# A projection stage of a gated cross-attention kernel: operands laid out turned on the host, stage reordered

## Chip, cores and metric

One NeuronCore of a Trainium2 chip runs the kernel. The metric is the device time of one execution in microseconds; the kernel before takes 779.61 us (median of 3 runs, 779.47 to 779.71).

## The reference

Eight batches of 512 tokens with 256 features pass through a gated cross-attention and a gated low-rank feed-forward layer, all in fp32:

```python
q = split_heads(_layernorm(x) @ Wq.T + bq)      # 16 heads of 16
k = split_heads(ctx_1024 @ Wk.T + bk)
v = split_heads(ctx_1024 @ Wv.T + bv)
scores = einsum('bhqd,bhkd->bhqk', q, k) / sqrt(16) + relative_bias
scores = where(key_padding_mask, scores, -inf)
out = softmax(scores) @ v                       # heads joined
x = x + tanh(g_xattn) * (out @ Wo.T + bo)
P = _layernorm(x) @ U1
x = x + tanh(g_ffn) * (gelu(P @ V1 + b1) @ U2 @ V2 + b2)
```

## The kernel before

Each engine runs a program of its own, in the order written; semaphores tie them. There are three stages: projection (to about 115 us), attention over 128 (head, batch) pairs, and output projection with feed-forward (from about 605 us). fp32 products are made of three matmuls each: an operand is split into a rounded high part (`_h`, fp32r) and the remainder (`_l`), and high x high, high x low and low x high are summed in PSUM.

**Projection of batch b.** TensorE turns the 512 x 256 context (`turn_tokens`, eight 128 x 128 transposes) into PSUM banks 0 and 1; ScalarE rounds it into `cT_h` (`ctx_parts`, L535) and VectorE subtracts for `cT_l` (`ctx_parts`, L692). x goes the same way over banks 2 and 3 (`x_parts`), but first it is normalised: VectorE makes the statistics (L698, L703), GpSimd takes the root of the variance (`reciprocal_root`, L422 and L424), VectorE subtracts the mean and scales (`normalise`, L709, four tiles). `mv` and `rstd` are single buffers. TensorE then makes V (`project_values`, `by_tokens`), K (`by_width`, banks 4 and 5) and Q (banks 6 and 7). VectorE copies V out (`copy_values`, L734).

**Splitting Q and K.** Each (z = 0 for Q, 1 for K) is written as three bf16 pieces in `parts`. ScalarE evicts PSUM twice, once as bf16 (L581) and once as fp32 into `zf` (L584), in `high_part`; VectorE subtracts in `rest` (L727); ScalarE rounds the remainder to the second piece (`middle_part`, L535); GpSimd subtracts for the third (`low_part`, L429). SP stores the three pieces to DRAM (L331) and, when batches 0 to 5 are stored, reloads them stacked by head (`load_stacks`, L288 and L292), on which the first scores wait (`stack_early`). Batches 6 and 7 follow the same way later.

**Order.** VectorE, batch by batch: `ctx_parts(b+1)`, `statistics(b+2)`, `rest(1, b)`, `x_parts(b+1)`, `copy_values(b+1)`, `rest(0, b)`, `normalise(b+2)`. ScalarE: `ctx_parts(b+1)`, `high_part(1, b)`, `x_parts(b+1)`, `high_part(0, b)`, `middle_part(1, b)`, `middle_part(0, b)`. GpSimd: `reciprocal_root(b+2)`, `low_part(1, b)`, `low_part(0, b)`. TensorE: K(b), turn context b+1, Q(b), turn x b+1, V(b+1). After batch 7's key projection TensorE and VectorE interleave the first scores (`scores`, `bias_scores`, L978 and L776) with what is left. Weights are turned at the start by TensorE (`turn_weight`), and GpSimd widens the mask row and clears buffers (L436 to L445). The batches run in pairs in hardware loops (`turns`).

Of the kernel before, what the change touches and what calls it, by code (L numbers as in the profile page):

```python
# [49 lines left out]
def flamingo_kernel(nc, x, ctx_in, mask, g_xattn, g_ffn, rel_bias, Wq, bq, Wk, bk, Wv, bv, Wo, bo,  # L50
# [16 lines left out]
    with ExitStack() as ctx:  # L67
# [61 lines left out]
        with ExitStack() as phase:  # L129
            x_in = sb("x_in", [P, 2, TT, D], stack=phase)  # L130
            c_in = sb("c_in", [P, 2, TT, D], stack=phase)
            xT_h = sb("xT_h", [P, J, S], F32R, stack=phase)
# [4 lines left out]
            parts = sb("parts", [P, 2, 2, 3 * J, S], BF16, stack=phase)
            w_raw = sb("w_raw", [P, 4, J, D], stack=phase)
        with ExitStack() as phase:
            p_sb = sb("p_sb", [P, 2 * GROUP, TT, S], stack=phase)  # L140
            t_sb = sb("t_sb", [P, 2, TT, S], stack=phase)
# [19 lines left out]
        wt_done = sem("wt_done")  # L161
# [21 lines left out]
        qk_copied = [sem("q_copied"), sem("k_copied")]  # L183
# [50 lines left out]
        c_v = ctx_in.rearrange("b (t p) d -> b p t d", p=P)  # L234
# [40 lines left out]
        def _(sp):  # L275
# [42 lines left out]
            def project(i, last):  # L318
                if last:
# [80 lines left out]
        def _(pool):  # L400
# [5 lines left out]
            for s in (*qk_copied, *split_done):  # L406
                pool.sem_inc(s, 1)
# [24 lines left out]
            reciprocal_root(0, moments, rstd[:, :], mv[:, :, 1], var_eps, rstd_done)  # L432
# [5 lines left out]
            reciprocal_root(1, moments, rstd[:, :], mv[:, :, 1], var_eps, rstd_done)  # L438
# [8 lines left out]

            def project(i, last):
                for u in range(2):
                    b = 2 * i + u  # L450
                    if not last:
                        reciprocal_root(b + 2, moments, rstd[:, :], mv[:, :, 1], var_eps, rstd_done)
                    if not (last and u == 1):
                        low_part(1, b, u)
                        low_part(0, b, u)
# [19 lines left out]
            turns(pool, B // 2, project)  # L475
# [38 lines left out]
            reciprocal_root(0, moments3, rstd[:, :], mv[:, :, 1], var_eps3, rstd3)  # L514
# [18 lines left out]
        def _(act):  # L533
# [10 lines left out]
            def turn_high(w):  # L544
# [53 lines left out]
            def project(i, left):  # L598
                for u in range(2):
                    b, more = 2 * i + u, u < 2 * left + 1  # L600
                    if more:
                        ctx_parts(b + 1)
# [565 lines left out]
```

## Time and profile before

| | us |
|---|---|
| median of 3 runs | 779.61 |
| profiled execution | 777.79 |
| its span | 776.0 |
| TensorE busy | 709.0 (91%) |
| VectorE busy | 564.6 (73%) |
| ScalarE busy | 546.8 (70%) |
| GpSimd busy | 405.7 (52%) |

The span runs from the first instruction to the last; the execution's own time has 1.8 us around it. Busy time averages over stages with different limits: in the slices of the projection stage VectorE is at 8 or 9 tenths and TensorE at 8 or 9, in attention TensorE alone is at 9. Start times in timelines are microseconds from the span's start. Rows of the same instruction in succession are merged (x2, x4), and the time is then that from the first start to the last end.

### The profile page before, as it was taken

The numbers are of one execution on the slowest core, as the hardware profiler recorded it, in microseconds if no ns is written. First come the engines' busy times: TensorE is split into PE (matmuls) and PEld (weight loads), VectorE is DVE, ScalarE is ACT, GpSimd is POOL, SyncE is SP. The second block draws the span as 40 slices with busy tenths as digits, with TensorE's granted clock in tenths as the row PEclk, the third lists the DMA queues.
The fourth block names the chain that finished last, engine by engine and source line by source line (L and its number), as shares of the span: only waits on it lengthen the run. The fifth ranks groups of instructions, "written<-read, shape, count | busy, mean of one in ns | idle before, by whom it ended". The sixth has DMA issues, their size and how long they took to land.

```text
span 776.0 us, 13863 instructions
## 1 busy us (share of the span) xinstructions
PE 709.0 (91%) x4750; PEld 459.6 (59%) x4750; DVE 564.6 (73%) x1427; ACT 546.8 (70%) x722; POOL 405.7 (52%) x380
## 2 busy tenths in 40 slices
PE   6799867899999999999999999999999558988996
PEld 6688755466566655666556665666656345555552
DVE  4999968587787778778778777877877275666541
ACT  2477667688888888888888888888888134545433
POOL 2556555465566656656556655655655153434410
PEclk9999989999999999999999999999999789999999
DMA  6566574561551551642642633524610312222201
GB/s 196 171 228 205 189 199 144 120 144 42 115 141 31 130 131 27 143 112 43 148 104 47 150 89 62 147 69 86 146 44 10 116 56 86 82 81 81 81 27 54
DMA packets 54607, 83.00 MB, mean 107 GB/s; under 512 B 8625, under 2 KB 38865, under 8 KB 51666
## 3 DMA queue, kind: packets, MB, share of 16 engines
q1 hardware_dynamic: 46866, 74.89, 37.0%
q10 hardware_dynamic: 7680, 7.34, 3.0%
q8 instruction: 33, 0.54, 0.3%
q14 instruction: 28, 0.23, 0.1%
HBM read 61.22 MB, written 20.97 MB: 106 GB/s over the span
## 4 chain that ended last, share of the span: by engine, by line
PE 75%; DVE 9%; ACT 5%; DMA 5%; issue 3%; POOL 2%; SPq 1%; ACTq 0%; DVEq 0%; POOLq 0%
PE ps L1023 28%; PE ps L978 16%; PE ps L1036 15%; PE ps L930 6%; PE ps L1098 4%; ACT hT L678 3%; PE ps L1091 3%; DMA k_st<-qk_parts_dram 2%; DVE zf L727 2%; PE ps L1133 2%; DVE x_in L709 2%; PE ps L1081 1%; DVE stats L698 1%; DMA qk_parts_dram<-parts 1%; DMA c_in<-in_ctx_dram 1%
## 5 line engine op out<-in xcount | busy, mean ns | idle before, releaser
L776 DVE CUSTOM_DVE_ANT_0 t_sb<-ps,bias_sb 128x512 f32<-128x512 f32 x512 | 335.1, 685 | 109.7 <-PE ps L978 109.2
L463 POOL TENSOR_TENSOR t_sb<-mx,t_sb 128x512 f32<-128x512 f32 x256 | 261.0, 1041 | 180.1 <-DVE mx L776 180.1
L625 ACT ACTIVATE p_sb<-ps 128x1024 f32<-128x1024 f32 x256 | 258.8, 1011 | 24.7 <-PE ps L1023 24.7
L1023 PE MATMUL ps<-ident,t_sb 128*128 128x128 f32 x2048 | 267.0, 273 | 0.5 <-ACT t_sb L594 0.3
L1023 PEld LDWEIGHTS ps<-ident,t_sb 128*128 128x128 f32 x2048 | 237.6, 141 | 22.0 <-issue 2.7
L594 ACT ACTIVATE t_sb<-t_sb,mx 128x512 f32<-128x512 f32 x256 | 180.0, 715 | 58.3 <-DVE mx L776 58.3
L978 PE MATMUL ps<-k_st,q_st 97*128 97x512 bf16 x512 | 176.5, 385 | 11.5 <-DMA k_st<-qk_parts_dram 7.8
L1036 PE MATMUL ps<-p_sb,v_win 128*32 128x512 f32 x1024 | 136.3, 607 | 0.6 <-ACT p_sb L625 0.6
L978 PEld LDWEIGHTS ps<-k_st,q_st 97*128 97x128 bf16 x512 | 49.5, 98 | 124.1 <-DVE mx L776 112.1
L678 ACT ACTIVATE hT<-ps,b_col 128x512 f32<-128x512 f32 x64 | 40.5, 684 | 39.7 <-PE ps L1091 39.7
L422 POOL TENSOR_TENSOR rstd<-mv,eps_pow 128x4 f32<-128x4 f32 x16 | 8.7, 545 | 96.7 <-DVE mv L703 96.7
L1036 PEld LDWEIGHTS ps<-p_sb,v_win 128*32 128x32 f32 x1024 | 20.7, 108 | 51.3 <-issue 50.9
L1098 PE MATMUL ps<-hT,u_sb 128*64 128x512 f32 x128 | 34.5, 618 | 14.7 <-ACT hT L678 14.7
L429 POOL TENSOR_TENSOR parts<-zf,parts 128x1024 bf16<-128x1024 f32 x14 | 33.9, 2433 | 17.8 <-ACT parts L535 17.8
L776 DVE DVE_READ_ACCUMULATOR2_ANT mx<- 128x1 f32 x512 | 42.6, 83 | 0.0
L709 DVE TENSOR_SCALAR xn<-x,mv,rstd 128x256 f32<-128x256 f32 x32 | 25.0, 840 | 11.3 <-POOL rstd L424 11.3
L930 PE MATMUL ps<-wT_h,n_h 128*128 128x256 f32 x64 | 20.6, 322 | 12.5 <-DVE n_l L692 8.8
L471 POOL TENSOR_TENSOR o_turned<-o_turned,o_recip 128x256 f32<-128x256 f32 x32 | 19.9, 621 | 21.9 <-DVE o_recip L821 21.9
L709 DVE TENSOR_SCALAR x_in<-x_in,mv,rstd 128x256 f32<-128x256 f32 x32 | 30.0, 996 | 1.3 <-POOL rstd L424 1.3
L1091 PE MATMUL ps<-pT,v_h 128*128 128x512 f32 x64 | 27.9, 437 | 2.8 <-DVE pT L692 2.8
L507 POOL TENSOR_TENSOR x<-x,row_b 128x1024 f32<-128x1024 f32 x8 | 24.4, 3048 | 8.8 <-DVE xn L709 8.8
L535 ACT ACTIVATE parts<-zf 128x1024 bf16<-128x1024 f32 x16 | 17.2, 1076 | 14.9 <-DVE zf L727 14.9
(97 smaller groups left out, 814.4 us busy)
## 6 DMA issues: line engine op xcount, KB each, us to landing
bias_sb<-xattn_relative_bias_dram SPq DMA_DIRECT2D x16, 1024.0 KB, 6.3
qk_parts_dram<-parts SPq DMA_DIRECT2D x16, 768.0 KB, 4.3
q_st<-qk_parts_dram SPq DMA_DIRECT2D x15, 384.0 KB, 7.7
k_st<-qk_parts_dram SPq DMA_DIRECT2D x15, 384.0 KB, 9.8
x_in<-in_x_dram ACTq DMA_DIRECT2D x8, 512.0 KB, 5.3
values_dram<-o_sb SPq DMA_DIRECT2D x128, 32.0 KB, 1.7
n_in<-values_dram SPq DMA_DIRECT2D x8, 512.0 KB, 4.1
x<-in_x_dram SPq DMA_DIRECT2D x8, 512.0 KB, 5.0
```

Of the source, the lines that this page charges most:

```text
L463: ins = nc.gpsimd.tensor_tensor(t_sb[:, s % 2, t, :], mx[:, s % 2, t:t + 1].broadcast_to([P, S]), t_sb[:, s % 2, t, :], ALU.subtract)
L594: ins = nc.scalar.activation(t_sb[:, s % 2, t, :], t_sb[:, s % 2, t, :], ACT.Identity, bias=mx[:, s % 2, t:t + 1], scale=-1.0)
L625: nc.scalar.activation(p_sb[:, s % (2 * GROUP), 2 * p:2 * p + 2, :], ps[:, 2 + 2 * p:4 + 2 * p, :], ACT.Exp, scale=-1.0).then_inc(exp_done, 1)
L678: nc.scalar.activation(hT[:, f, :], ps[:, 4 + f % FF_BANKS, :], ACT.Gelu_apprx_tanh, bias=b1_col[:, f:f + 1]).then_inc(gelu_done, 1)
L709: ins = nc.vector.tensor_scalar(dst[:, t, :], src[:, t, :], mv[:, t, 0:1], rstd[:, t:t + 1], ALU.subtract, ALU.mult)
L776: nc.vector.tensor_tensor_reduce(out=t_sb[:, s % 2, t, :], in0=ps[:, t % 2, :], in1=bias_sb[:, u, t, :], scale=1.0, scalar=LOWEST, op0=ALU ...
L930: ins = nc.tensor.matmul(dst, a, b, start=(n == 0), stop=(n == len(terms) - 1))
L978: nc.tensor.matmul(ps[:, t % 2, :], q_st[0:MROW + 1, u, lo:lo + P], k_st[0:MROW + 1, u, b * S:(b + 1) * S], start=True, stop=True).then_in ...
L1023: ins = nc.tensor.transpose(ps[:, 2 + k, t * P:(t + 1) * P], t_sb[:, w, t, k * P:(k + 1) * P], ident[:, :])
L1036: ins = nc.tensor.matmul(ps[VW * g:VW * (g + 1), bank, :], v_win[:, h, (first + g) * TT + t, :], p_sb[:, (s - t + g) % (2 * GROUP), t, :], ...
L1091: ins = nc.tensor.matmul(ps[:, 4 + f % FF_BANKS, :], v1[:, f * P:(f + 1) * P], pT[:, :], start=(n == 0), stop=(n == 1))
L1098: ins = nc.tensor.matmul(ps[RANK * k:RANK * (k + 1), 7, :], u2_sb[:, f + k, :], hT[:, f + k, :], start=(f == 0), stop=(f == FJ - 2))
```

## The change

The host hands over the context as (batch, feature, token) and the four attention weights transposed. TensorE turns neither; ScalarE rounds and VectorE subtracts straight from the loaded tiles in SBUF. Wq carries the factor SCALE, so that the eviction of Q needs none. `normalise` moves to ScalarE as activation with scale `rstd` and bias `shift` = -mean x rstd, which VectorE makes in `shift_by_mean`. The fp32 eviction into `zf` is gone: `rest` adds the bias and subtracts the bf16 piece straight from PSUM, two instructions of 512 columns. `rstd`, `shift`, `cT_h` and `cT_l` have two buffers. All loops of the stage are written out, and the order on each engine is new; `middle_part(0, b-1)` and `rest(0, b-1)` move into batch b. The bodies of `project` removed on each engine are those printed above and are left out here:

```diff
+            for b in range(B - 1):
+                if b + 2 < B:
+                    reciprocal_root(b + 2, moments, var_eps, rstd_done)
+                low_part(1, b, b % 2)
+                low_part(0, b, b % 2)
...
-            def turn_high(w):
-                act.wait_ge(wt_done, w + 1)
+            def weight_high(w):
                 n = WEIGHT_ORDER[w]
-                copy(wT_h[:, n].rearrange("p j d -> p (j d)"), ps[:, 4 + w, :]).then_inc(wt_high, 1)
+                act.wait_ge(weights_in[n], 16)
+                nc.scalar.activation(wT_h[:, n], w_raw[:, n], ACT.Identity, scale=SCALE if n == 0 else 1.0).then_inc(wt_high, 1)
...
             def ctx_parts(b):
-                act.wait_ge(ctx_turned, b + 1)
-                copy(cT_h[:, :, :], ps[:, 0:2, :]).then_inc(ctx_high, 1)
+                act.wait_ge(c_loaded[b % 2], 16 * (b // 2 + 1))
+                if b >= 2:
+                    act.wait_ge(qk_done[1], b - 1)
+                copy(cT_h[:, b % 2], c_in[:, b % 2]).then_inc(ctx_high, 1)
             def x_parts(b):
                 act.wait_ge(x_turned, b + 1)
+                if b:
+                    act.wait_ge(qk_done[0], b)
                 copy(xT_h[:, :, :], ps[:, 2:4, :]).then_inc(x_high, 1)
...
+            def load_ctx(b):
+                act.wait_ge(ctx_low, b - 1)
+                act.dma_start(c_in[:, b % 2], c_v[b]).then_inc(c_loaded[b % 2], 16)
+            def load_x(b):
+                act.dma_start(x_in[:, b % 2], x_v[b]).then_inc(x_loaded[b % 2], 16)
+            def normalise(b):
+                u = b % 2
+                act.wait_ge(shift_done, b + 1)
+                for t in range(TT):
+                    ins = nc.scalar.activation(x_in[:, u, t], x_in[:, u, t], ACT.Identity, bias=shift[:, u, t:t + 1], scale=rstd[:, u, t:t + 1])
+                ins.then_inc(xn_done, 1)
+            def high_part(z, b):
+                bank, u = (6, 4)[z], b % 2
                 act.wait_ge(qk_done[z], b + 1)
-                act.wait_ge(parts_stored[z][u], 16 * (i + 1))
+                act.wait_ge(parts_stored[z][u], 16 * (b // 2 + 1))
                 for j in range(J):
-                    nc.scalar.activation(parts[:, z, u, j, :], ps[:, bank + j, :], ACT.Identity, bias=qk_b[:, z, j:j + 1], scale=scale)
-                act.wait_ge(split_done[z], b + 1)
-                for j in range(J):
-                    ins = nc.scalar.activation(zf[:, z, j, :], ps[:, bank + j, :], ACT.Identity, bias=qk_b[:, z, j:j + 1], scale=scale)
-                ins.then_inc(qk_copied[z], 1)
+                    ins = nc.scalar.activation(parts[:, z, u, j, :], ps[:, bank + j, :], ACT.Identity, bias=qk_b[:, z, j:j + 1])
+                ins.then_inc(qk_high[z], 1)
...
+            weight_high(0)
+            ctx_parts(0)
+            normalise(0)
+            weight_high(1)
+            weight_high(2)
+            for b in range(B):
+                x_parts(b)
+                if b + 2 < B:
+                    load_x(b + 2)
+                if b:
+                    middle_part(0, b - 1, (b - 1) % 2)
+                if b + 1 < B:
+                    ctx_parts(b + 1)
+                    normalise(b + 1)
+                if b == 0:
+                    weight_high(3)
+                    act.wait_ge(bq_scaled, 1)
+                high_part(1, b)
+                if b + 2 < B:
+                    load_ctx(b + 2)
+                if b == B - 1:
+                    for t in range(2, TT):
+                        lower(0, 0, t)
+                high_part(0, b)
+                if b < B - 1:
+                    middle_part(1, b, b % 2)
...
+            def shift_by_mean(b):
+                u = b % 2
+                dve.wait_ge(rstd_done, b + 1)
+                nc.vector.scalar_tensor_tensor(out=shift[:, u, :], in0=mv[:, :, 0], scalar=-1.0, in1=rstd[:, u, :],
+                                               op0=ALU.mult, op1=ALU.mult).then_inc(shift_done, 1)
+            def weight_low(w):
                 dve.wait_ge(wt_high, w + 1)
                 n = WEIGHT_ORDER[w]
-                less(wT_l[:, n].rearrange("p j d -> p (j d)"), ps[:, 4 + w, :], wT_h[:, n].rearrange("p j d -> p (j d)")).then_inc(wt_low, 1)
+                if n == 0:
+                    nc.vector.scalar_tensor_tensor(out=wT_l[:, n], in0=w_raw[:, n], scalar=SCALE, in1=wT_h[:, n].bitcast(F32),
+                                                   op0=ALU.mult, op1=ALU.subtract).then_inc(wt_low, 1)
+                else:
+                    less(wT_l[:, n], w_raw[:, n], wT_h[:, n]).then_inc(wt_low, 1)
             def ctx_parts(b):
                 dve.wait_ge(ctx_high, b + 1)
-                less(cT_l[:, :, :], ps[:, 0:2, :], cT_h[:, :, :]).then_inc(ctx_low, 1)
+                less(cT_l[:, b % 2], c_in[:, b % 2], cT_h[:, b % 2]).then_inc(ctx_low, 1)
             def x_parts(b):
                 dve.wait_ge(x_high, b + 1)
                 less(xT_l[:, :, :], ps[:, 2:4, :], xT_h[:, :, :]).then_inc(x_low, 1)
             def rest(z, b, u):
-                dve.wait_ge(qk_copied[z], b + 2)
-                nc.vector.tensor_tensor(zf[:, z], zf[:, z], parts[:, z, u, 0:J, :], ALU.subtract).then_inc(rest_done[z], 1)
+                bank = (6, 4)[z]
+                dve.wait_ge(qk_high[z], b + 1)
+                dve.wait_ge(split_done[z], b + 1)
+                for j in range(J):
+                    ins = nc.vector.scalar_tensor_tensor(out=zf[:, z, j, :], in0=ps[:, bank + j, :], scalar=qk_b[:, z, j:j + 1],
+                                                         in1=parts[:, z, u, j, :], op0=ALU.add, op1=ALU.subtract)
+                ins.then_inc(rest_done[z], 1)
...
+            statistics_x(0)
+            weight_low(0)
+            shift_by_mean(0)
             ctx_parts(0)
+            weight_low(1)
+            weight_low(2)
+            statistics_x(1)
             dve.wait_ge(biases_in, 48)
             nc.vector.tensor_scalar(qk_b[:, 0, :], qk_b[:, 0, :], SCALE, None, ALU.mult).then_inc(bq_scaled, 1)
...
+            for b in range(B):
+                u, more = b % 2, b + 1 < B
+                if more:
+                    shift_by_mean(b + 1)
+                x_parts(b)
+                if b:
+                    rest(0, b - 1, 1 - u)
+                if more:
+                    ctx_parts(b + 1)
+                copy_values(b)
+                if b == 0:
+                    weight_low(3)
+                if not more:
+                    for t in range(TT):
+                        bias_scores(0, 0, t)
+                rest(1, b, u)
+                if b + 2 < B:
+                    statistics_x(b + 2)
+            for t in range(TT):
+                bias_scores(0, 1, t)
...
             def project_values(b):
                 pe.wait_ge(ctx_low, b + 1)
+                pe.wait_ge(wt_low, 1)
+                if b:
+                    pe.wait_ge(v_copied, b)
+                by_tokens(0, cT_h[:, b % 2], cT_l[:, b % 2], 2).then_inc(v_done, 1)
+            def turn_queries(b):
+                pe.wait_ge(xn_done, b + 1)
+                if b:
+                    pe.wait_ge(x_low, b)
+                turn_tokens(x_in[:, b % 2], 2).then_inc(x_turned, 1)
...
+            for b in range(B):
+                if b:
+                    turn_queries(b)
+                project_values(b)
+                if not b:
+                    turn_queries(b)
+                    pe.wait_ge(wt_low, 3)
+                if b:
+                    pe.wait_ge(rest_done[1], b)
+                by_width(4, 1, cT_h[:, b % 2], cT_l[:, b % 2]).then_inc(qk_done[1], 1)
+                pe.wait_ge(x_low, b + 1)
+                if b:
+                    pe.wait_ge(rest_done[0], b)
+                if b + 1 < B:
+                    by_width(6, 0, xT_h, xT_l).then_inc(qk_done[0], 1)
...
-            pe.wait_ge(qk_copied[1], B + 1)
+            pe.wait_ge(rest_done[1], B)
...
+    laid = dict(inputs)
+    laid["ctx_1024"] = _np.asarray(inputs["ctx_1024"]).transpose(0, 2, 1)
+    for w in ("Wq", "Wk", "Wv", "Wo"):
+        laid["L0_xattn_" + w] = _np.asarray(inputs["L0_xattn_" + w]).T
```

## Rows read from the trace of the kernel before

**Rows 1.** Windows: busy us of each engine over two batches (instructions), granted clock, DMA share.

```profile
56.80:80.20 23.40, 21.08 (x129) 18.04 (x128) 22.36 (x38) 17.02 (x24) 13.75 (x8) 1.00 0.73 233
```

**Rows 2.** Timeline of VectorE (DVE), projection stage: start, us, instruction, tiles, count [idle before].

```profile
35.05 1.19 DVE L727 TENSOR_TENSOR zf<-zf,parts 128x1024 f32<-128x1024 f32 x1
...
50.62 5.05 DVE L709 TENSOR_SCALAR x_in<-x_in,mv,rstd 128x256 f32<-128x256 f32 x4
...
56.73 1.39 DVE L698 BATCH_NORM_STATS2 stats<-x_in 128x6 f32<-128x256 f32 x4
58.26 0.38 DVE L703 BATCH_NORM_AGGREGATE mv<-stats 128x2 f32<-128x6 f32 x4
...
59.67 1.22 DVE L692 TENSOR_TENSOR xT_l<-ps,xT_h 128x1024 fp32r<-128x1024 f32 x1
60.80 1.28 DVE L734 TENSOR_TENSOR v_all<-ps,bv_row 128x512 f32 x2
62.00 2.44 DVE L727 TENSOR_TENSOR zf<-zf,parts 128x1024 f32<-128x1024 f32 x1
...
92.85 1.20 DVE L727 TENSOR_TENSOR zf<-zf,parts 128x1024 f32<-128x1024 f32 x1
```

**Rows 3.** The chain that ended last, in order of time, about the handover to attention.

```profile
99.48 2.19 POOL parts L429
...
120.14 0.98 DVE zf L727
```

**Rows 4.** Timeline of GpSimd (POOL) beside the row at 62.00.

```profile
61.22 2.15 POOL L429 TENSOR_TENSOR parts<-zf,parts 128x1024 bf16<-128x1024 f32 x1 [0.32 <-ACT parts L535]
```

**Rows 5.** Timeline of GpSimd (POOL), last stage: root, then its next instruction.

```profile
658.61 0.20 POOL L422 TENSOR_TENSOR rstd<-mv,eps_pow 128x4 f32<-128x4 f32 x1 [9.72 <-DVE mv L703]
658.89 1.02 POOL L424 TENSOR_TENSOR rstd<-rstd,eps_pow 128x4 f32<-128x4 f32 x1
659.88 2.38 POOL L486 TENSOR_TENSOR x<-x,row_b 128x1024 f32<-128x1024 f32 x1
```

**Rows 6.** Timeline of VectorE (DVE), the same moment.

```profile
660.01 3.36 DVE L709 TENSOR_SCALAR xn<-x,mv,rstd 128x256 f32<-128x256 f32 x4 [1.48 <-POOL rstd L424]
```

**Rows 7.** Timeline of GpSimd (POOL), start of the kernel.

```profile
15.78 3.74 POOL L436 TENSOR_SCALAR k_st<-o_sb 1x4096 bf16<-1x4096 uint8 x1 [0.18 <-POOL rstd L424]
...
26.11 3.51 POOL L440 MEMSET q_st<- 1x4096 bf16 x1
29.67 2.02 POOL L443 MEMSET v_win<- 128x1024 f32 x2
```

**Rows 8.** Timeline of VectorE (DVE), start of the kernel.

```profile
26.09 6.07 DVE L709 TENSOR_SCALAR x_in<-x_in,mv,rstd 128x256 f32<-128x256 f32 x4 [0.37 <-POOL rstd L424]
```

**Rows 9.** Groups of instructions of VectorE (DVE): count | busy us, mean ns | idle before.

```profile
L899 DVE SCALAR_TENSOR_TENSOR y_out<-ps,gates,x 128x512 f32<-128x512 f32 x16 | 11.3, 743 | 12.8 <-PE ps L1133 12.8
...
L759 DVE TENSOR_SCALAR qk_b<-qk_b 128x2 f32<-128x2 f32 x1 | 0.2, 158 | 0.0
```

**Rows 10.** Timeline of ScalarE (ACT), projection stage.

```profile
60.06 1.08 ACT L535 ACTIVATE parts<-zf 128x1024 bf16<-128x1024 f32 x1
...
65.44 1.01 ACT L535 ACTIVATE cT_h<-ps 128x1024 fp32r<-128x1024 f32 x1
66.35 1.25 ACT L581 ACTIVATE parts<-ps,qk_b 128x512 bf16<-128x512 f32 x2
```

**Rows 11.** DMA issues at 1.74 to 1.80: count, KB each, us to landing.

```profile
x_in<-in_x_dram ACTq DMA_DIRECT2D x1, 512.0 KB, 9.4
```

**Rows 12.** Timeline of TensorE (PE), projection stage.

```profile
32.21 1.10 PE L923 MATMUL ps<-ident,x_in 128*128 128x128 f32 x8 [3.39 <-DVE x_in L709]
...
40.59 1.04 PE L923 MATMUL ps<-ident,c_in 128*128 128x128 f32 x8
```

**Rows 13.** Groups of instructions of the whole kernel, from the page.

```profile
L978 PE MATMUL ps<-k_st,q_st 97*128 97x512 bf16 x512 | 176.5, 385 | 11.5 <-DMA k_st<-qk_parts_dram 7.8
```

**Rows 14.** Windows, as in rows 1, right after the idle stretch.

```profile
33.80:37.10 3.30, 3.30 (x18) 3.30 (x17) 3.15 (x9) 3.30 (x6) 1.81 (x2) 0.52 0.48 167
```

More of the change, by code:

```diff
@@ L446, in _ @@
             pool.wait_ge(win_zero, 3)
[L448 to L455, printed above, removed]
             def take_values(h, u):
@@ L596, in lower @@
                     ins.then_inc(lowered_act, 1)
[L598 to L602, printed above, removed]
-                    if u + 1 < 2 * left:
-                        load_ctx(b + 3, 1 - u)
-                    high_part(1, b, i, u)
-                    if more:
-                        x_parts(b + 1)
-                    if u + 1 < 2 * left:
-                        load_x(b + 3, 1 - u)
-                    if not more:
-                        for t in range(2, TT):
-                            lower(0, 0, t)
-                    high_part(0, b, i, u)
-                    if more:
-                        middle_part(1, b, u)
-                        middle_part(0, b, u)
-            turns_left(act, B // 2, project)
+            weight_high(0)
[24 more added lines that the diff above has]
+                    middle_part(1, b, b % 2)
             def exponentials(i, s, p, free=True):
@@ L777, in bias_scores @@
                                                scalar=LOWEST, op0=ALU.add, op1=ALU.max, accum_out=mx[:, s % 2, t:t + 1]).then_inc(biased, 1)
-            def project(i, last):
-                for u in range(2):
-                    b, more = 2 * i + u, not (last and u == 1)
-                    if more:
-                        ctx_parts(b + 1)
-                    if not last:
-                        statistics(b + 2, x_in[:, u], x_loaded[u], 16 * (i + 2), half_stats, moments)
-                    if more:
-                        rest(1, b, u)
-                        x_parts(b + 1)
-                        copy_values(b + 1)
-                    else:
-                        for t in range(TT):
-                            bias_scores(0, 0, t)
-                        rest(1, b, u)
-                        for t in range(TT):
-                            bias_scores(0, 1, t)
-                    rest(0, b, u)
-                    if not more:
-                        for s, z in ((2, 1), (3, 0)):
-                            for t in range(TT):
-                                bias_scores(0, s, t)
-                            dve.wait_ge(middle_done[z], B)
-                            nc.vector.tensor_tensor(parts[:, z, u, 2 * J:3 * J, :], zf[:, z], parts[:, z, u, J:2 * J, :],
-                                                    ALU.subtract).then_inc(split_done[z], 1)
-                    if not last:
-                        normalise(b + 2, x_in[:, u], x_in[:, u], rstd_done, xn_done)
@@ L810, in _ @@
+            for t in range(TT):
+                bias_scores(0, 1, t)
+            rest(0, B - 1, 1)
+            for s, z in ((2, 1), (3, 0)):
+                for t in range(TT):
+                    bias_scores(0, s, t)
+                dve.wait_ge(middle_done[z], B)
+                nc.vector.tensor_tensor(parts[:, z, 1, 2 * J:3 * J, :], zf[:, z], parts[:, z, 1, J:2 * J, :],
+                                        ALU.subtract).then_inc(split_done[z], 1)
             for s in range(4, AHEAD_S + 1):
```

159 lines of the change are left out of this document (43 added, 116 removed).

## The prediction

> **What bounds the kernel now.** The change touches only the projection stage, the first 115 us or so of the 776.0 us span, so I read that stage: first the busy times by stretch, then VectorE's timeline, then GpSimd's and ScalarE's beside it. Over two batches, 56.80 to 80.20, VectorE is busy 22.36 of 23.40 us, TensorE 21.08, ScalarE 17.02, GpSimd 13.75 [rows 1]. VectorE sets the pace. The mark I use is the start of `rest(1, b)` (L727) on VectorE: 35.05 for b = 0 and 92.85 for b = 5 [rows 2], so a batch takes 57.80 / 5 = 11.56 us. What attention waits for is the last piece of batch 5, `low_part(0, 5)` on GpSimd, which ends at 99.48 + 2.19 = 101.67 [rows 3]: then SP stores it, reloads six batches of stacks and the scores begin. That handover is the same code after the change, so the shift of this one end is the shift of all that follows. Before, it lies 101.67 - 92.85 = 8.82 us behind the start of `rest(1, 5)`.
>
> Two rows must be read with care. The `zf` subtraction at 62.00 took 2.44 us where its sisters take 1.20 [rows 2], and GpSimd's `low_part` ran from 61.22 to 63.37 [rows 4]: 63.37 + 1.07 is 64.44, just where the row ends. So a VectorE subtraction with both inputs in SBUF stands still until GpSimd's instruction is over. The `normalise` at 50.62 took 5.05 us for four small instructions for the same reason [rows 2].
>
> **What the change takes away.** Per batch VectorE loses `normalise` (up to 5.05 us for four), TensorE eight transposes (1.04 us) [rows 2, 12], ScalarE two pairs of `zf` evictions (1.25 us a pair, as for the pair at 66.35) [rows 10] and gains four scalings. By engine sums VectorE would need 1.9 (statistics) + 0.1 + 1.1 + 1.3 + 1.1 + 1.2 + 1.3 = 8.0 us, ScalarE about 7.6, TensorE 21.08 / 2 - 1.04 = 9.5. Sums are not what decides here, because the new order hangs the engines in a ring.
>
> **The ring.** On VectorE one batch is now `shift(b+1)`, `x_parts(b)`, `rest(0, b-1)`, `ctx_parts(b+1)`, `copy_values(b)`, `rest(1, b)`, `statistics(b+2)`. Before, four other pieces lay between the statistics and their use, and they covered GpSimd's root; now `shift` comes right behind the statistics, so that VectorE waits for the root in every batch and everything queued behind it waits too. `middle_part(0, b-1)` also stands on ScalarE ahead of `ctx_parts(b+1)`, whose product VectorE then awaits. I walk once round from the start of `rest(1, b)`:
> 1. `rest(1, b)`: two scalar_tensor_tensor from PSUM. The same form takes 743 ns [rows 9]; the second starts some 80 ns before the first ends, as with all pairs here: 1.32.
> 2. Statistics 1.39, gap, and aggregates to 58.64: 58.64 - 56.73 = 1.91 [rows 2].
> 3. GpSimd's root with VectorE idle: 0.28 from the start of the add to that of the power, 0.99 from there to GpSimd's next instruction [rows 5], and 0.08 for the signal: 1.35.
> 4. GpSimd's next instruction is `low_part(1, b)`. Its input is ready: `middle_part(1, b)` follows `rest(1, b)` at once and is done about 2.4 us after our mark, 2 us early. `shift` has two SBUF inputs. Who gets through? In the last stage the same race is run: GpSimd's next instruction starts at 659.88, VectorE's first `normalise` at 660.01, and the four take 3.36 us [rows 6], which ends 1.1 us behind GpSimd's end at 662.27 [rows 5]. VectorE lost. At the start it lost even when it was issued first (26.09 against 26.11: 6.07 us for four) [rows 7, 8]. So `shift` stands still for `low_part(1, b)`: 2.15 [rows 4]. The bounds are 0 and 2.15; the rows say 2.15.
> 5. `shift` itself, 128x4: 158 ns for a 128x2 form [rows 9]: 0.14.
> 6. `x_parts(b+1)`: 1.13 to the next start (59.67 to 60.80) [rows 2].
> 7. `rest(0, b)`: 1.40 to its end.
> 8. `middle_part(0, b)` on ScalarE: 1.06 to 1.08 [rows 10] and 0.07 for two signals: 1.14.
> 9. `low_part(0, b)` starts at once: 2.15. ScalarE meanwhile rounds the context and signals VectorE some 1.0 us after `low_part` began [rows 10]; `ctx_parts(b+2)` now reads both inputs from SBUF (before: from PSUM), so it waits for the end.
> 10. `ctx_parts`: 1.13. 11. `copy_values`: 1.20 (60.80 to 62.00) [rows 2]. Then the next `rest(1)`.
>
> Sum: 1.32 + 1.91 + 1.35 + 2.15 + 0.14 + 1.13 + 1.40 + 1.14 + 2.15 + 1.13 + 1.20 = 15.02 us a batch against 11.56: five of them cost 5 x 3.46 = **+17.3 us**. TensorE is not in the ring: with 9.5 us of work it idles 5.5 of 15. Nor are the loads: the next x is asked for some 13 us and the next context some 11 us before they are used, and x took 9.4 us to land even in the crowded start [rows 11].
>
> **The end of the stage.** `low_part(0, 5)` now ends after steps 1 to 9, 12.7 us behind the start of `rest(1, 5)`, against 8.82: **+3.9**. It waits a batch longer in the order.
>
> **The start.** x lands 9.4 us after its issue at 1.75 [rows 11], at 11.15; statistics to 13.1, root to 14.6, `shift(0)` 14.7, `ctx_parts(0)` 15.8. GpSimd then has the mask row, 3.74 us as at 15.78 [rows 7], which holds up the subtraction of Wk (two SBUF inputs) to 19.5; Wk and Wq 0.6 each, 20.7; statistics 22.6; bias 0.1; root 24.1. Now GpSimd starts a memset of 3.51 us [rows 7] just as `shift(1)` comes. What this pair does no row shows. The row nearest by GpSimd's side says blocked (26.09, the same memset, but a one-input scaling at two elements a step) [rows 8]; the row nearest by VectorE's side was blocked by an instruction that reads, which a memset doesn't. Not blocked: 24.2, then 1.13, `ctx_parts(1)` 1.13, `copy_values` 1.20, Wo 0.6: `rest(1, 0)` starts at 28.2. Blocked: 27.6, `ctx_parts(1)` held by the two memsets of 2.02 in all [rows 7], and `rest(1, 0)` at 32.6. Each row is near on one side only, so I take the middle, 30.4, and keep both ends. Against 35.05: **-4.7** (from -6.9 to -2.4). Loading the operands already turned is what gains here.
>
> **Behind the stage.** TensorE's scores of the second (head, batch) waited for ScalarE's copy, long done; now they wait for `rest(1, 7)`, which lies behind four `bias_scores` on VectorE. The chain has that subtraction at 120.14, 1.05 us ahead of the next `t_sb` [rows 3]; now it is 1.40 long, then a score matmul of 385 ns [rows 13] and its start-up must pass: +0.9, and +0.2 for the second `rest`. **+1.1**. ScalarE's two evictions fewer gain nothing, since VectorE is full there. Loops written out: nothing, and the later stages keep their code (their `normalise` stays on VectorE): 0.
>
> **Sum.** -4.7 + 17.3 + 3.9 + 1.1 = +17.6. The profiled execution took 777.8 us, 1.8 less than the median of 779.6; on the median that gives **797.2 us**.
>
> The Trainium skill, SBUF — State Buffer, section "SBUF: two separate sides", says that the port pair shared by VectorE and GpSimd is an exclusive lock held for the whole instruction, and that a VectorE instruction with two SBUF inputs contends for it only with a GpSimd one that reads SBUF. The first half is what the rows at 62.00 and 61.22 show; by the second, the memset lets `shift(1)` through, and the sum is the lower end below.
>
> **Rivals.**
> - The memset doesn't hold `shift(1)`, since it writes only: start -6.9, so +15.4, **795.0**, chance 0.40. If it does: -2.4, so +19.9, 799.5, chance 0.30. Both have my ring, and the forecast stands between them for the case of 0.70. The first of the two is the one of the Trainium skill's rule.
> - `shift` slips through ahead of `low_part(1, b)`. The ring falls to 15.02 - 2.15 = 12.87, the end term to 10.5 - 8.8 = +1.7. For it: the two come only 0.02 to 0.13 us apart. Against it: GpSimd won both races shown [rows 5 to 8]. -6.9 + 6.5 + 1.7 + 1.1 = +2.4, **782**; with the memset 785. Chance 0.10.
> - No blocking at all, neither of `shift` nor of `ctx_parts`: the ring then runs over ScalarE: 1.40 + 1.91 + 1.49 + 0.14 + 1.13 + 1.40 + 0.95 + 0.91 + 1.7 + 1.25 = 12.3 (the 1.7 is four scalings, an estimate of 0.42 each from 1.01 for 1024 columns and 1.25 for two of 512 [rows 10]). -6.9 + 3.7 + 1.7 + 1.1 = -0.4, **779**. Chance 0.04; 62.00 speaks against it.
> - The ring doesn't close as I read it and TensorE is the bound, 9.5 us a batch: -6.9 - 10.3 + 3.9 + 1.1 = -12.2, **767**. It is what the engine sums promise. Chance 0.06: each link is a wait or an order in the code.
> - Slower still, by TensorE's clock: it idles about 3.6 us before every query projection. After an idle stretch of 3.39 us [rows 12] the granted clock was 0.52 over 33.80 to 37.10 [rows 14], the lower level of 1.2 GHz. If it stayed there, a batch would need up to twice 9.5 less some overlap, about 17, and the ring would give way from 15 us on: 5 x 2 = +10, **807**. If it falls only now and then, the slack hides it (a key projection ends some 7 us before ScalarE takes it). Chance 0.08.
> - Small gains or losses left (0.02).
>
> **How the numbers follow.** The forecast is the first case. The range runs from 784 to 804: it takes in 795 to 799.5 with an error of 0.5 us per batch of the ring on either side (792 to 802), the upper part of the second rival and the lower part of the clock's. A measurement of this kernel tells about 0.2% from no change, 1.6 us. Faster 0.07 (TensorE as bound, part of no blocking), same 0.05, slower 0.88.
>
> **What would show it.** `rest(1, b)` starting every 15 us on VectorE, with `scalar_tensor_tensor` into `shift` of about 2.2 us each and `cT_l` of 2.2 to 2.4 instead of 1.22; VectorE idle for 1.4 us after the aggregates; `low_part(0, 5)` ending at 116 to 120; first scores 12.9 later; attention and the last stage unchanged in length. A `shift` row of 0.1 us is the second rival; a `shift(1)` of 3.6 or of 0.1 settles the memset; transposes of x every 9.5 us would make the whole argument wrong, and so would a `cT_l` of 1.2 beside a running `low_part`.

## The result and the profile after

| | before, us | after, us |
|---|---|---|
| median | 779.66 (4 runs, 779.47 to 782.05) | 791.77 (4 runs, 789.80 to 794.15) |
| profiled execution | 777.8 | 789.8 |
| its span | 776.0 | 788.0 |
| TensorE busy | 709.0 | 705.0 (89%) |
| VectorE busy | 564.6 | 556.7 (71%) |
| ScalarE busy | 546.8 | 544.4 (69%) |
| GpSimd busy | 405.7 | 398.3 (51%) |

The changed kernel takes 1.0149 times as long (95% interval 1.0115 to 1.0184): 12.1 us slower, where 797.2 had been forecast. Every engine has less work than before, and the kernel is slower.

First the windows of after, columns as in rows 1: two batches, each from one start of `rest(1, b)` on VectorE to the next. They answer to [rows 1].

```profile
56.06:70.78 14.72, 11.17 (x65) 9.18 (x63) 11.11 (x19) 8.74 (x13) 5.49 (x4) 0.97 0.53 180
...
85.47:100.15 14.68, 11.27 (x57) 9.21 (x56) 11.07 (x19) 8.24 (x13) 5.46 (x4) 0.88 0.55 180
```

A batch takes 14.7 us where it took 11.56, and no engine fills it: TensorE is busy 11.2 us (part of them at a granted clock below full), VectorE 11.1, ScalarE 8.7, GpSimd 5.5. VectorE was busy 96% of the time before and is at 75% now. That is the picture of a ring of waits, and VectorE's timeline over the first of these batches shows it. It answers to [rows 2, 6].

```profile
56.06 1.39 DVE L729 SCALAR_TENSOR_TENSOR zf<-ps,qk_b,parts 128x512 f32<-128x512 f32 x2
57.38 1.39 DVE L687 BATCH_NORM_STATS2 stats<-x_in 128x6 f32<-128x256 f32 x4
58.91 0.38 DVE L692 BATCH_NORM_AGGREGATE mv<-stats 128x2 f32<-128x6 f32 x4
60.69 2.10 DVE L704 SCALAR_TENSOR_TENSOR shift<-mv,rstd 128x4 f32<-128x4 f32 x1 [1.40 <-POOL rstd L415]
62.71 1.21 DVE L681 TENSOR_TENSOR xT_l<-ps,xT_h 128x1024 fp32r<-128x1024 f32 x1
63.85 1.39 DVE L729 SCALAR_TENSOR_TENSOR zf<-ps,qk_b,parts 128x512 f32<-128x512 f32 x2
67.32 2.34 DVE L681 TENSOR_TENSOR cT_l<-c_in,cT_h 128x1024 fp32r<-128x1024 f32 x1 [2.07 <-ACT cT_h L521]
69.58 1.28 DVE L738 TENSOR_TENSOR v_all<-ps,bv_row 128x512 f32<-128x512 f32 x2
70.78 0.73 DVE L729 SCALAR_TENSOR_TENSOR zf<-ps,qk_b,parts 128x512 f32<-128x512 f32 x1
```

GpSimd's timeline over the same batch answers to [rows 4, 5]:

```profile
59.37 0.20 POOL L413 TENSOR_TENSOR rstd<-mv,eps_pow 128x4 f32<-128x4 f32 x1 [5.51 <-DVE mv L692]
59.64 1.01 POOL L415 TENSOR_TENSOR rstd<-rstd,eps_pow 128x4 f32<-128x4 f32 x1
60.62 2.15 POOL L420 TENSOR_TENSOR parts<-zf,parts 128x1024 bf16<-128x1024 f32 x1
66.41 2.16 POOL L420 TENSOR_TENSOR parts<-zf,parts 128x1024 bf16<-128x1024 f32 x1 [3.64 <-ACT parts L521]
```

`shift` works on 128 x 4 values and takes 2.10 us, because `low_part(1, b)` came 0.07 us earlier: 60.62 + 2.15 = 62.77, and 60.69 + 2.10 = 62.79. `cT_l` takes 2.34 us and ends 1.09 behind the end of `low_part(0, b)` at 68.57. Between them VectorE idles 1.40 for the root and 2.07 for ScalarE's `cT_h`, which stands behind `middle_part(0, b)`.

The start, on VectorE (first four lines), and `rest(1, 5)` at the end of the stage. The start answers to [rows 8] and to the first line of [rows 2], the last line to the last of [rows 2].

```profile
9.21 1.41 DVE L687 BATCH_NORM_STATS2 stats<-x_in 128x6 f32<-128x256 f32 x4 [9.21 <-DMA x_in<-in_x_dram]
...
22.14 0.16 DVE L704 SCALAR_TENSOR_TENSOR shift<-mv,rstd 128x4 f32<-128x4 f32 x1 [1.42 <-POOL rstd L415]
...
23.35 1.22 DVE L681 TENSOR_TENSOR cT_l<-c_in,cT_h 128x1024 fp32r<-128x1024 f32 x1
...
26.28 1.41 DVE L729 SCALAR_TENSOR_TENSOR zf<-ps,qk_b,parts 128x512 f32<-128x512 f32 x2
...
100.15 1.40 DVE L729 SCALAR_TENSOR_TENSOR zf<-ps,qk_b,parts 128x512 f32<-128x512 f32 x2
```

And on GpSimd, where the memset answers to [rows 7] and `low_part(0, 5)` to [rows 3]:

```profile
22.16 3.51 POOL L431 MEMSET q_st<- 1x4096 bf16 x1
...
110.50 2.17 POOL L420 TENSOR_TENSOR parts<-zf,parts 128x1024 bf16<-128x1024 f32 x1 [3.64 <-ACT parts L521]
```

The 12.0 us of span, term by term:
- Start: `rest(1, 0)` at 26.28, before 35.05: -8.77.
- Ring: (100.15 - 26.28) / 5 = 14.77 a batch, before 11.56: 5 x 3.21 = +16.05.
- End of the stage: `low_part(0, 5)` ends at 110.50 + 2.17 = 112.67, 12.52 behind `rest(1, 5)`, before 8.82: +3.70. The three make +11.0.
- Behind it, on VectorE: the first scores, and those of the second pair that wait for `rest(1, 7)`.

```profile
126.89 0.69 DVE L779 CUSTOM_DVE_ANT_0 t_sb<-ps,bias_sb 128x512 f32<-128x512 f32 x1 [4.85 <-PE ps L965]
...
131.46 1.40 DVE L729 SCALAR_TENSOR_TENSOR zf<-ps,qk_b,parts 128x512 f32<-128x512 f32 x2
133.49 0.69 DVE L779 CUSTOM_DVE_ANT_0 t_sb<-ps,bias_sb 128x512 f32<-128x512 f32 x1 [0.62 <-issue]
```

The same stretch of the kernel before:

```profile
115.50 0.69 DVE L776 CUSTOM_DVE_ANT_0 t_sb<-ps,bias_sb 128x512 f32<-128x512 f32 x1 [6.27 <-PE ps L978]
...
120.06 1.22 DVE L727 TENSOR_TENSOR zf<-zf,parts 128x1024 f32<-128x1024 f32 x1
121.19 0.68 DVE L776 CUSTOM_DVE_ANT_0 t_sb<-ps,bias_sb 128x512 f32<-128x512 f32 x1
```

From the stage's end to the first scores it is 14.22 us against 13.83 (+0.4), and from there to the second pair 6.60 against 5.69 (+0.9). That makes 12.3; attention and the last stage give 0.3 back.

### The profile page after: what moved, and what is told of

Same layout as the page of the kernel before. It is cut to its first block, busy times and chain, and to the rows that moved or that the text cites. A ratio compares the mean times of both kernels' runs of the same rounds, so it can differ in the third digit from the quotient of the medians.

```text
span 788.0 us, 13571 instructions
## 1 busy us (share of the span) xinstructions
PE 705.0 (89%) x4670; PEld 454.3 (58%) x4670; DVE 556.7 (71%) x1419; ACT 544.4 (69%) x722; POOL 398.3 (51%) x380
## 4 chain that ended last, share of the span: by engine, by line
PE 72%; ACT 3%; DVE 3%; DMA 2%; issue 1%; SPq 1%; POOL 1%; ACTq 0%; DVEq 0%
PE ps L1004 27%; PE ps L1017 15%; PE ps L965 15%; PE ps L920 5%; PE ps L1079 4%; ACT hT L667 3%; PE ps L1072 3%; PE ps L1114 2%; DMA k_st<-qk_parts_dram 1%; PE ps L1062 1%; DMA x<-in_x_dram 1%; DVE t_sb L779 1%; DMA qk_parts_dram<-parts 1%; SPq L281 0%; DVE xn L698 0%
## 5 line engine op out<-in xcount | busy, mean ns | idle before, releaser
L413 POOL TENSOR_TENSOR rstd<-mv,eps_pow 128x4 f32<-128x4 f32 x16 | 3.7, 229 | 104.8 <-DVE mv L692 104.8
L1079 PE MATMUL ps<-hT,u_sb 128*64 128x512 f32 x128 | 34.5, 618 | 14.7 <-ACT hT L667 14.7
L420 POOL TENSOR_TENSOR parts<-zf,parts 128x1024 bf16<-128x1024 f32 x14 | 30.0, 2144 | 29.0 <-ACT parts L521 29.0
L920 PE MATMUL ps<-xT_h,wT_h 128*128 128x512 f32 x32 | 17.9, 559 | 18.1 <-DVE zf L729 17.9
L920 PE MATMUL ps<-wT_h,n_h 128*128 128x256 f32 x64 | 20.3, 317 | 12.3 <-DVE n_l L681 8.6
L920 PE MATMUL ps<-wT_h,cT_h 128*128 128x256 f32 x64 | 19.8, 310 | 11.3 <-DVE cT_l L681 9.5
```

The source lines that it names most:

```text
L420: nc.gpsimd.tensor_tensor(parts[:, z, u, 2 * J:3 * J, :], zf[:, z], parts[:, z, u, J:2 * J, :], ALU.subtract).then_inc(split_done[z], 1)
L920: ins = nc.tensor.matmul(dst, a, b, start=(n == 0), stop=(n == len(terms) - 1))
L1079: ins = nc.tensor.matmul(ps[RANK * k:RANK * (k + 1), 7, :], u2_sb[:, f + k, :], hT[:, f + k, :], start=(f == 0), stop=(f == FJ - 2))
```

## The experiments

My theory: two waits of the ring are GpSimd's reading instructions holding a VectorE instruction with two SBUF inputs. The rivals: the ring is ScalarE's or TensorE's, and the long rows only absorb a wait that would stand elsewhere; or the clock. Each run was timed beside the kernel before (778.5 in the first four runs below, 779.2 in the others); a ratio is to that kernel.

**Write only.** Each of GpSimd's two subtractions of a batch is replaced by two memsets, which only write. The third bf16 piece of Q and K is left out by it (it is zero); waits and signals stay.

```diff
-                nc.gpsimd.tensor_tensor(parts[:, z, u, 2 * J:3 * J, :], zf[:, z], parts[:, z, u, J:2 * J, :],
-                                        ALU.subtract).then_inc(split_done[z], 1)
+                nc.gpsimd.memset(spare[:, :], 0).then_inc(spare_done, 1)
+                pool.wait_ge(spare_done, 2 * b + 2 - z)
+                nc.gpsimd.memset(parts[:, z, u, 2 * J:3 * J, :], 0.0).then_inc(split_done[z], 1)
```

> The changed kernel, but GpSimd's low_part only writes: two fills of about 0.8 us each instead of a subtraction that reads (the third bf16 piece is left out, set to zero). Waits and signals stay. Theory (the port is shared only with a GpSimd instruction that reads SBUF): shift rows fall from 2.1 to 0.16 us and cT_l rows from 2.33 to 1.22 although GpSimd is busy at the same moments; the ring falls from 14.8 to about 12.3 us a batch, the time to about 777. Rival A (any busy GpSimd instruction blocks): shift rows of 0.9 to 1.6 us, ring 13.3 to 14. Rival B (no port at all, VectorE waits on signals): shift rows stay near 2.1, time 790.

Measured: 776.42, ratio 0.9969 (0.9951 to 0.9987). VectorE of this kernel, in the ring:

```profile
48.75 1.23 DVE L684 TENSOR_TENSOR cT_l<-c_in,cT_h 128x1024 fp32r<-128x1024 f32 x1 [2.07 <-ACT cT_h L524]
...
56.51 0.16 DVE L707 SCALAR_TENSOR_TENSOR shift<-mv,rstd 128x4 f32<-128x4 f32 x1 [1.40 <-POOL rstd L417]
```

GpSimd beside it:

```profile
48.73 0.95 POOL L424 MEMSET parts<- 128x1024 bf16 x1
...
56.42 0.85 POOL L422 MEMSET spare<- 128x896 uint8 x1
```

The memset at 56.42 started 0.09 us ahead of `shift`, and `shift` took 0.16; in the changed kernel a subtraction that started 0.07 ahead held it for 2.10. `rest(1, b)` came every (89.20 - 26.57) / 5 = 12.53 us. Both holds are gone and 2.24 us a batch with them; what is left is the ring over ScalarE that the prediction put at 12.3, and no instruction of it waits for the end of a memset. The difference of the two ratios, 0.018 or about 14 us, is more than the whole loss of the change: 5 x 2.24 = 11.2 in the ring and the rest behind it, where the memsets are also shorter (1.86 the two, 2.15 the subtraction).

**A fill that reads.** The memset of the start becomes a tensor_scalar on the same tile.

```diff
-            nc.gpsimd.memset(q_st[MROW:MROW + 1, 0, :], 1.0).then_inc(mask_done, 1)
+            nc.gpsimd.tensor_scalar(q_st[MROW:MROW + 1, 0, :], k_st[MROW:MROW + 1, 0, :], 0.0, 1.0, ALU.mult, ALU.add).then_inc(mask_done, 1)
```

> The changed kernel, but the row of ones is made by a scaling that reads the mask row (times 0 plus 1) instead of a memset; the result is the same. Theory: shift(1), 0.16 us beside the memset, is now held for all of that instruction, some 3.6 us; the start of rest(1, 0) moves from 26.3 to about 29.8 and the time from about 790 to 793. Rival (memset and scaling alike don't hold it, the instruction is just early enough): shift(1) 0.16 us and 790.

Measured: 792.06, ratio 1.0169 (1.0147 to 1.0191). That interval overlaps the changed kernel's (1.0115 to 1.0184), so the rows carry this reading and not the time. VectorE:

```profile
22.02 0.16 DVE L704 SCALAR_TENSOR_TENSOR shift<-mv,rstd 128x4 f32<-128x4 f32 x1 [1.42 <-POOL rstd L415]
22.10 1.22 DVE L681 TENSOR_TENSOR xT_l<-ps,xT_h 128x1024 fp32r<-128x1024 f32 x1
23.24 3.52 DVE L681 TENSOR_TENSOR cT_l<-c_in,cT_h 128x1024 fp32r<-128x1024 f32 x1
```

GpSimd:

```profile
22.08 3.60 POOL L431 TENSOR_SCALAR q_st<-k_st 1x4096 bf16<-1x4096 bf16 x1
```

The start got longer by 2.2 us (`rest(1, 0)` at 28.48), but not where I had it. `shift(1)` started 0.06 us ahead of the fill and was through; `xT_l`, which reads PSUM and SBUF, ran beside it untouched; `cT_l`, which reads SBUF twice, was held until 26.76, 1.08 behind the fill's end. In the changed kernel the same `cT_l` at 23.35 took 1.22 beside the memset. So reading is what holds an instruction with two SBUF inputs, and here only one that had not started yet. It also says that `shift(1)` of the changed kernel was no test of the memset: it started at 22.14, 0.02 ahead. `cT_l` beside it is one, and so is the write-only run.

**Shift later.** `shift_by_mean(b + 1)` moves behind `rest(0, b - 1)`.

```diff
-                if more:
-                    shift_by_mean(b + 1)
                 x_parts(b)
                 if b:
                     rest(0, b - 1, 1 - u)
                 if more:
+                    shift_by_mean(b + 1)
                     ctx_parts(b + 1)
```

> The changed kernel with one line moved: shift_by_mean(b+1) behind rest(0, b-1) on VectorE instead of ahead of x_parts(b). Theory (root and low_part lie in the ring only because shift stands in front): x_parts runs at once behind the statistics while GpSimd makes the root and low_part(1, b), shift finds GpSimd idle; from the ring of 14.8 go 1.4 us of root and 2.1 us of blocking, to about 11.1 to 11.4 us a batch, the time to 769 to 774, which is faster than the kernel before. Rival (the root must be waited for anyway and only the block goes): 12.7 us a batch, 779 to 780. Rival (neither is on the path): 790.

Measured: 772.00, ratio 0.9917 (0.9900 to 0.9933); ring (84.72 - 27.20) / 5 = 11.50. VectorE:

```profile
53.66 1.22 DVE L681 TENSOR_TENSOR xT_l<-ps,xT_h 128x1024 fp32r<-128x1024 f32 x1 [0.21 <-ACT xT_h L521]
54.80 1.40 DVE L729 SCALAR_TENSOR_TENSOR zf<-ps,qk_b,parts 128x512 f32<-128x512 f32 x2
56.12 0.84 DVE L704 SCALAR_TENSOR_TENSOR shift<-mv,rstd 128x4 f32<-128x4 f32 x1
```

Two instructions that take an input from PSUM now run beside GpSimd's root and its `low_part` (54.79 to 56.94); only the last 0.8 us of the latter is met. I had expected `shift` to find GpSimd idle and the ring at 11.1 to 11.4; this remainder is where it missed, and `cT_l` is held as before (2.33). One call moved behind two others takes 3.27 us off every batch and 0.0232 off the ratio, about 18 us. No work was removed, so ring and hold, not engine time, were the loss.

**The layout alone.** The kernel before with context and weights from the host turned and two buffers of `cT_h` and `cT_l`. One order comes with it: the load of a later context now waits for `cT_l` and stands behind `high_part(1, b)` on ScalarE.

```diff
-                copy(cT_h[:, :, :], ps[:, 0:2, :]).then_inc(ctx_high, 1)
+                copy(cT_h[:, u], c_in[:, u]).then_inc(ctx_high, 1)
...
-                less(cT_l[:, :, :], ps[:, 0:2, :], cT_h[:, :, :]).then_inc(ctx_low, 1)
+                less(cT_l[:, u], c_in[:, u], cT_h[:, u]).then_inc(ctx_low, 1)
...
-                        turn_tokens(c_in[:, v], 0).then_inc(ctx_turned, 1)
```

> The kernel before with the layout alone: context and weights turned on the host, two buffers for the context parts, no turning on TensorE; order, normalise on VectorE and both evictions as before. Theory: VectorE stays the bound and loses nothing, and its cT_l, now with two inputs in SBUF, can be held by low_part; the start gains 2 to 5 us and the batches stay at 11.6 to 12.2: 776 to 781. Rival (the whole gain of 8.8 us at the start comes from the layout and holds): 770 to 772. Rival (TensorE's transposes were the path): 11.6 less 1, about 766.

Measured: 784.38, ratio 1.0069 (1.0052 to 1.0086): a miss, start and batches both. `rest(1, 0)` starts at 33.76, only 1.3 earlier, and a batch takes (97.16 - 33.76) / 5 = 12.68, 1.12 more. VectorE:

```profile
63.34 2.27 DVE L729 TENSOR_TENSOR zf<-zf,parts 128x1024 f32<-128x1024 f32 x1
65.54 1.38 DVE L711 TENSOR_SCALAR x_in<-x_in,mv,rstd 128x256 f32<-128x256 f32 x4
67.69 2.31 DVE L694 TENSOR_TENSOR cT_l<-c_in,cT_h 128x1024 fp32r<-128x1024 f32 x1 [0.78 <-ACT cT_h L533]
```

GpSimd:

```profile
66.78 2.14 POOL L427 TENSOR_TENSOR parts<-zf,parts 128x1024 bf16<-128x1024 f32 x1 [2.25 <-ACT parts L533]
```

Taking an operand from SBUF instead of PSUM exposes it to the hold: `cT_l` is at 2.31 to 2.33 in every second batch, 1.23 when it read PSUM. That is 3.3 of the 5.6 us that five batches lose. Most of the rest is VectorE's wait for V's product in the same batches: idle 1.53, 0.64 and 0.35 us ahead of L736 at 37.62, 62.13 and 86.94, where the kernel before had 0.77 at the first and none at the others. Ahead of the second of these waits TensorE, with no context to turn, idled 2.60 us, and its next matmuls of 128 x 256 took 0.41 us where the kernel before has 0.28; the granted clock from 56 to 68 was 0.86, before it was 1.00. No run separates this from the moved load.

**Scaling on ScalarE alone.** The kernel before with `normalise` as in the change.

```diff
+            def normalise(b, u):
+                act.wait_ge(shift_done, b + 1)
+                for t in range(TT):
+                    ins = nc.scalar.activation(x_in[:, u, t], x_in[:, u, t], ACT.Identity, bias=shift[:, u, t:t + 1], scale=rstd[:, u, t:t + 1])
...
-                        normalise(b + 2, x_in[:, u], x_in[:, u], rstd_done, xn_done)
+                        shift_by_mean(b + 2, u)
```

> The kernel before with one part of the change: normalise on ScalarE with scale and shift, the shift made by VectorE where normalise stood; layout, both evictions, order and loops as before. Theory (at the start it is the four scalings, held by GpSimd's mask row and memset for 8 us in all, that cost; in the batches they cost 1.4 to 5.0 us of VectorE): the start gains 6 to 8 us; a batch takes 10.5 to 11.5 us, since VectorE now waits some 3 us for ScalarE's four scalings and context; 767 to 773. Rival (the layout made the gain at the start): 778. Rival (ScalarE with 10.3 us of work and waits becomes the bound at 12): 780.

Measured: 780.73, ratio 1.0018 (1.0000 to 1.0036): near for the start, a miss in the batches; the time is that of the second rival. `rest(1, 0)` starts at 29.14, 5.9 earlier, and a batch takes (93.92 - 29.14) / 5 = 12.96. VectorE of this kernel:

```profile
60.22 2.15 DVE L726 SCALAR_TENSOR_TENSOR shift<-mv,rstd 128x4 f32<-128x4 f32 x1
65.42 1.23 DVE L704 TENSOR_TENSOR cT_l<-ps,cT_h 128x1024 fp32r<-128x1024 f32 x1 [3.05 <-ACT cT_h L537]
```

ScalarE:

```profile
62.40 0.60 ACT L570 ACTIVATE x_in<-x_in,shift,rstd 128x256 f32<-128x256 f32 x1 [1.01 <-DVE shift L726]
...
62.91 1.57 ACT L570 ACTIVATE x_in<-x_in,shift,rstd 128x256 f32<-128x256 f32 x3
64.38 1.00 ACT L537 ACTIVATE cT_h<-ps 128x1024 fp32r<-128x1024 f32 x1
```

The held `shift` delays the scaling, the scaling stands ahead of `cT_h` on ScalarE, and VectorE idles 3.05 us for `cT_h`. In the one of the five batches in which `shift` is free (0.15 at 48.58), the subtraction ahead of it is held instead (2.47 at 46.20), and the wait is 3.93. The gain at the start, 5.9, is more than given back by 5 x 1.40 = 7.0.

**Copy of V first**, and the same together with the later shift.

```diff
                     rest(0, b - 1, 1 - u)
+                copy_values(b)
                 if more:
                     ctx_parts(b + 1)
-                copy_values(b)
```

> The changed kernel with copy_values(b) ahead of ctx_parts(b+1) on VectorE. Theory (cT_l is held until low_part(0, b-1) ends, and copy_values stands idle behind it): the copy runs in the 2 us in which VectorE waits for cT_h, cT_l still ends with low_part plus 1.1 us, and the ring falls by some 0.5 us and at most the 1.2 us of the copy, since ScalarE's high_part(1, b) then comes last: 14.2 to 14.3 us a batch, the time 787 to 788. Rival (the copy is not in the ring): 790.

Measured: 786.97, ratio 1.0108 (1.0083 to 1.0133); ring (98.51 - 26.23) / 5 = 14.46. The copy fills VectorE's wait for `cT_h` (0.88 left of 2.07), but the ring loses only 0.3 us where I had expected 0.5: `cT_l` is still held (2.33), and where the copy had stood VectorE now waits 0.79 for ScalarE's first pieces of K.

> The changed kernel with both moves: shift_by_mean(b+1) behind rest(0, b-1) and then copy_values(b) ahead of ctx_parts(b+1). Theory: with the shift out of the ring (11.5 us a batch in the run before this one) the copy fills the wait for cT_h, and 0.3 to 0.5 us more go: 11.0 to 11.2 a batch, 769 to 771. Rival (ScalarE's own row of middle_part, ctx_parts, normalise and high_part is the path): 11.5 and 772.

Measured: 769.84, ratio 0.9901 (0.9874 to 0.9928); ring (82.31 - 26.38) / 5 = 11.19, again 0.3 better than without the copy's move. Each of the two gains is read from the rows; the intervals of the times overlap those of the kernels without the move.

**The shift on GpSimd, order by readiness.** GpSimd makes -mean and the product behind its root. On VectorE the order is `rest(0, b-1)`, `x_parts(b)`, `copy_values(b)`, `ctx_parts(b+1)`, `rest(1, b)`, statistics; on ScalarE `ctx_parts(b+1)` goes ahead of `middle_part(0, b-1)`, and the context is asked for earlier. All of this is one run, so it does not say what each part is worth.

```diff
+                nc.gpsimd.tensor_tensor(shift[:, u, :], mv[:, :, 0], eps_pow[:, 2, :], ALU.mult).then_inc(mean_neg, 1)
...
+                nc.gpsimd.tensor_tensor(shift[:, u, :], shift[:, u, :], rstd[:, u, :], ALU.mult).then_inc(shift_done, 1)
...
-                if more:
-                    shift_by_mean(b + 1)
-                x_parts(b)
                 if b:
                     rest(0, b - 1, 1 - u)
+                x_parts(b)
+                copy_values(b)
                 if more:
                     ctx_parts(b + 1)
-                copy_values(b)
```

> The changed kernel with the shift made by GpSimd itself (mean times -1, times root), so VectorE never waits for the root, and with a new order: VectorE rest(0, b-1), x_parts(b), copy_values(b), ctx_parts(b+1), rest(1, b), statistics; ScalarE ctx_parts(b+1) ahead of middle_part(0, b-1) so that cT_l comes ahead of low_part; the context loaded earlier. Theory (only waits and the port hold the stage): TensorE becomes the bound at 9.2 to 9.8 us a batch, the stage ends 9 us ahead of late_shift's, 761 to 764. Rival (the loads or ScalarE's 7.9 us with its waits hold it at 10.5): 767 to 769.

Measured: 760.23, ratio 0.9777 (0.9746 to 0.9808), faster than both kernels; a batch takes (71.81 - 26.89) / 5 = 8.98, a little less than the 9.2 to 9.8 expected. A window of this kernel:

```profile
30.00:85.00 55.00, 54.33 (x327) 47.33 (x326) 49.01 (x93) 49.24 (x73) 41.08 (x37) 1.00 0.84 281
```

TensorE is busy 99% at full clock: with the wait for the root gone and some 0.3 us left of the hold of `cT_l`, the stage is bound by its matmuls, as the engine sums promised. The hold has changed sides here: GpSimd's two subtractions in a row at 49.92 took 5.25 us together instead of 4.3, and its neighbour `cT_l`, at 51.63, took 1.53. GpSimd is the engine with time to spare.

## Why the prediction was right, and where its terms were off

The direction, the mechanism and each link of the ring came out as walked. Two things were wrong: the start, and the reason given for its gain. The sum was +17.6 on the profiled execution and +12.0 was measured. The 5.6 between them is 4.1 at the start, 1.25 in the ring, 0.2 at the stage's end and 0.1 behind it.

- **The start** (forecast -4.7, measured -8.8) is two misses. The load: x landed 7.5 us after its issue instead of the 9.4 of [rows 11], so the steps stood some 1.9 early (statistics at 9.21, not 11.15). The write-only run and the reading fill have it as early (9.26, 9.10), the layout alone landed x after 8.8; why, no run shows. That the 1.9 held as far as `shift(1)` is partly luck: the mask row took 4.62 us (13.06) instead of 3.74, with `cT_l` of batch 0 begun 0.06 ahead of it, and from its end to the next statistics (18.74) it was 1.06 where the prediction has about 2.3, as it adds Wk's 0.6 behind the hold that already contains it. The memset: I took the middle between held and not held, and nothing was held, 2.2 more. `rest(1, 0)` came at 26.28 where "not blocked" said 28.2. In this trace `shift(1)` was 0.02 us ahead; the write-only run shows that a memset does not hold it even when it starts first. The Trainium skill, SBUF — State Buffer, section "SBUF: two separate sides", says that a VectorE instruction with two SBUF inputs contends only with a GpSimd one that reads SBUF. The write-only run (0.16 and 1.23 beside memsets) and the reading fill (3.52) agree with it. The row at 26.09 [rows 8] that spoke for a hold is of another form: a scaling with one SBUF input, whose first tile took 3.68 us beside that memset.
- **"Loading the operands already turned is what gains here"** is wrong. The layout alone moves the start by 1.3 us, the scaling on ScalarE alone by 5.9; in the change it is 8.8, and the 1.6 between is not assigned. The `normalise` of batch 1 at 26.09 [rows 8] had cost VectorE 6.07 beside GpSimd's memset; that is what went.
- **The ring** (15.02, measured 14.72 in the batch shown). Steps: `rest(1)` 1.32 and 1.32; statistics 1.91 and 1.91; root 1.35 and 1.40; held `shift` to the next start 2.29 and 2.02; `x_parts` 1.13 and 1.14; `rest(0)` 1.40 and 1.39; `middle_part` 1.14 and 1.17; held `cT_l` to the next start 3.28 and 3.17; copy 1.20 and 1.20. The mis-sized term is the hold: I added its 2.15 and 0.14 for `shift`, but VectorE starts 0.07 behind GpSimd and the small instruction ends with it.
- **The race** that the second rival (782) turned on went as the rows said: GpSimd first by 0.07 in the ring, `shift` 2.09 us in the median. With `shift` moved behind two calls, 3.27 us a batch is gone, more than the hold of 2.15: the 1.40 of idle time ahead of `shift` is gone from the rows as well.
- **No blocking at all** (rival 779, ring 12.3) is what the write-only run made: 12.53, and 776.4, as its start is early too.
- **TensorE as the bound** did not come, but the reordered kernel shows that a few places in the order, an earlier load and the engine of `shift` stood between.
- **The clock** (rival 807): granted clocks of 0.97 and 0.88 in two windows go with batches of 14.72 and 14.68 us, so the slack hides it. The batch from 41.06 to 56.06, at 0.80, took 15.00, but its 0.3 us more stand on VectorE ahead of `shift`, where one aggregate was issued late (44.43).
- **End of the stage** 3.9, measured 3.7 (`low_part(0, 5)` ended at 112.67 and not at 116 to 120, as the start and the ring were shorter); **behind it** 1.1, measured 1.3 less 0.3 further on.

## What to carry to other kernels

Removed engine time is worth nothing until the order lets the engines run apart: walk once round the order of the new code, from an instruction back to itself, and add waits as well as work, before trusting busy sums. An instruction with two SBUF inputs on VectorE should not be placed where the signal that releases it also releases a reading instruction of GpSimd; put work with a PSUM input there, or give the small operation to GpSimd itself. An operand moved from PSUM to SBUF to save a transpose can lose on VectorE more than TensorE gains: the layout alone cost 0.7%.

## What the runs showed of the hardware

- A few hundredths of a microsecond decide who is held: `shift` 0.06 ahead of a reading instruction took 0.16, and 0.07 behind one it took 2.10. At 0.02 the starts of the rows do not settle it: the scaling at 26.09 was ahead of the memset at 26.11 [rows 7, 8], and its first tile was held to 3.68 us.
- The hold works both ways: with `cT_l` of VectorE ahead (42.84), GpSimd's subtraction of 2.15, the second of two in a row from 41.06 in the reordered kernel, took 3.15.
- A GpSimd memset beside a VectorE instruction with two SBUF inputs costs nothing (1.22 beside 3.51 us of memset), while a fill that reads its source, 3.60 long, held the same instruction for 2.3 us. That is said of two SBUF inputs only: the one-input scaling at 26.09 was held by the same memset.
- ScalarE scales four tiles of 128 x 256 with scale and bias from SBUF in 2.06 us; I had estimated 1.7.
